# Softplus arguments in other slots and banks, and the last scan columns copied by VectorE, in a fused graph and Mamba kernel

**Profile.** The page is one execution under the profiler, slowest core; times in us unless marked ns, Lnnn a source line. Parts: engine busy times, 40 slices in busy tenths (PEclk is TensorE's granted clock), DMA queues, the critical chain, the costliest instruction groups (busy, mean ns, idle before and its releaser), DMA issues.

```text
span 4829.0 us, 86880 instructions
## 1 busy us (share of the span) xinstructions
PE 4376.5 (91%) x22400; PEld 3684.8 (76%) x22400; DVE 4096.5 (85%) x5136; ACT 3499.2 (72%) x9388; POOL 3822.3 (79%) x3211
## 2 busy tenths in 40 slices
PE   7999999999999999999999999999999999999865
PEld 6877777777777777777777777787777777777754
DVE  5048988898898889889888889888888988888898
ACT  2057877777787777778777778777777877777785
POOL 1048888888888888888888888888888888888887
PEclk9999999999999999999999999999999999999975
DMA  6443433344343334433333433333343433334200
GB/s 229 164 147 116 138 115 114 120 131 137 116 130 119 110 123 136 137 116 126 122 110 116 144 129 124 122 119 114 119 145 122 129 119 114 117 125 145 90 1 5
DMA packets 311109, 585.93 MB, mean 121 GB/s; under 512 B 34736, under 2 KB 34992, under 8 KB 309968
## 3 DMA queue, kind: packets, MB, share of 16 engines
q1 hardware_dynamic: 310480, 578.99, 36.9%
HBM read 562.08 MB, written 16.78 MB: 120 GB/s over the span
## 4 chain that ended last, share of the span: by engine, by line
PE 56%; issue 13%; POOL 12%; DVE 9%; ACT 8%; DMA 1%; DVEq 1%; ACTq 0%; POOLq 0%; SPq 0%
PE g L1060 20%; PE y L1080 9%; POOL bx L453 9%; PE m L1163 6%; PE m L1118 6%; PE m L1190 6%; DVE hx L846 5%; ACT hx L599 2%; PE m L1208 2%; DVE pr L855 2%; ACT bc L726 2%; POOL pr L468 2%; PE m L1223 1%; PE m L1139 1%; PE m L1108 1%
## 5 line engine op out<-in xcount | busy, mean ns | idle before, releaser
L846 DVE TENSOR_TENSOR_SCAN hx<-hx,bx 128x512 f32<-128x512 f32 x2048 | 2494.4, 1218 | 176.2 <-ACT hx L599 175.8
L453 POOL TENSOR_TENSOR bx<-du,bc 128x1024 f32<-128x1024 f32 x1024 | 2420.2, 2364 | 145.7 <-DVE hx L846 119.6
L1060 PE MATMUL g<-adj_sb,sup_sb 128*128 128x256 f32 x8192 | 1958.0, 386 | 2.1 <-DVE x1n L835 1.1
L599 ACT ACTIVATE hx<-delta,a_neg 128x256 f32<-128x256 f32 x4096 | 1789.6, 469 | 66.2
L1060 PEld LDWEIGHTS g<-adj_sb,sup_sb 128*128 128x128 f32 x8192 | 1529.7, 194 | 215.0 <-issue 20.9
L855 DVE TENSOR_TENSOR pr<-hx,bc 128x512 f32<-128x512 f32 x2048 | 1377.3, 673 | 79.8 <-PE y L1080 79.7
L1080 PE MATMUL y<-ident,pr 128*128 128x128 f32 x5632 | 798.5, 286 | 137.7 <-POOL pr L468 55.6
L1080 PEld LDWEIGHTS y<-ident,pr 128*128 128x128 f32 x5632 | 696.6, 148 | 251.4 <-POOL pr L468 79.6
L468 POOL TENSOR_TENSOR pr<-pr 128x512 f32<-128x512 f32 x640 | 821.7, 1284 | 9.6 <-DVE pr L855 9.4
L595 ACT ACTIVATE state<-hx 128x2 f32<-128x2 f32 x2044 | 336.3, 165 | 456.2 <-DVE pr L855 455.8
L1190 PE MATMUL m<-xc,wc 128*128 128x256 f32 x2048 | 485.9, 380 | 2.8 <-ACT delta L685 2.8
(11 more groups left out here) (96 smaller groups left out, 3154.2 us busy)
## 6 DMA issues: line engine op xcount, KB each, us to landing
adj_sb<-adj_g SPq DMA_DIRECT2D x1024, 256.0 KB, 2.8
sup_sb<-support SPq DMA_DIRECT2D x1024, 256.0 KB, 3.3
delta<-x_tok SPq DMA_DIRECT2D x16, 512.0 KB, 3.9
support<-ysb SPq DMA_DIRECT2D x16, 512.0 KB, 2.9
xin<-x_fm SPq DMA_DIRECT2D x32, 256.0 KB, 2.6
out<-ob SPq DMA_DIRECT2D x32, 256.0 KB, 2.0
bc<-w_in_t SPq DMA_DIRECT2D x2, 2048.0 KB, 11.2
bx<-w_out SPq DMA_DIRECT2D x2, 1024.0 KB, 9.4
```

Source lines behind the costliest of these rows:

```text
L453: pool.tensor_tensor(bx[:, k:k + 2, :].rearrange("p s (a t) -> p (s a) t", a=2), v, bc[:, 0, np_:np_ + 2, :].rearrange("p s (a t) -> p (s ...
L599: ins = act.activation(hx_bank[i % HX_RING][:, a * T:(a + 1) * T], delta[:, d, :], ACT.Exp, scale=a_neg[:, n:n + 1])
L846: dve.tensor_tensor_scan(hx, hx, bx[:, i % BX_RING, :], 0.0, ALU.mult, ALU.add).then_inc(scan_done, 1)
L1060: ins = pe.matmul(g_bank[:, f * T:(f + 1) * T], sup_sb[:, r % RING, kt % KL * F + f * P:kt % KL * F + (f + 1) * P], adj_sb[:, r % RING, kt ...
```

**Old kernel.**

- median of 3 runs: 4824.42 us
- profiled execution, its own time: 4830.82 us
- its span: 4829.0 us
- TensorE busy: 4376.5 us (91%)
- VectorE busy: 4096.5 us (85%)
- GpSimd busy: 3822.3 us (79%)
- ScalarE busy: 3499.2 us (72%)
- chain that ended last: PE 56%, issue 13%, POOL 12%, DVE 9%, ACT 8%
- 2400 to 2680 us (about two chunks): PE 258.90, DVE 247.71, POOL 235.28, ACT 213.19 us of 280

**Reference program.**

```python
x = x + adj @ (layernorm(x) @ gnn_weight) + gnn_bias       # adj: 8192 x 8192
h = layernorm(x) @ W_fc1.T + b_fc1                         # 512 wide
u, z = split(h @ W_in.T)                                   # 1024 channels each
u = silu(causal_conv(u, conv_w, taps=4) + conv_b)
dt, B, C = split(u @ W_xproj.T, [32, 48])
delta = softplus(dt @ W_dt.T + b_dt)                       # 1024 channels
# per channel and each of 16 states, along the 8192 tokens:
h_t = exp(delta_t * A) * h_(t-1) + delta_t * u_t * B_t
y_t = sum over the states of h_t * C_t
y = (y + u * D) * silu(z)
x = x + (y @ W_out.T) @ W_fc2.T + b_fc2
```

**Patch.** The softplus arguments (`dt_product` and ScalarE's read with the bias) get slots of their own, apart from the softplus, and other banks; several reads and pieces move by a slot or more; the copy of the last scan columns goes from ScalarE, ahead of the exponentials, to VectorE, behind the product. The waits follow the new order.

```diff
-DT_BANK = (0, 1, 1, 1)
-Y_BANK = (1, 0, 0, 0)
+DT_BANK = (0, 1, 1, 0)
+Y_BANK = (1, 0, 1, 0)
 O_BANK = 1
-AT_YBACK = (38, 39, 3, 6)
+AT_YBACK = (38, 39, 3, 5)
-AT_STORE = 13
+AT_STORE = 12
-AT_XN = 16
-AT_U = (18, 20, 23, 26)
+AT_XN = 17
+AT_HOLD = 14
+AT_U = (19, 20, 23, 26)
+AT_UREAD = (20, 22, 25, 28)
+AT_CREAD = (24, 27, 30, 33)
+AT_ZREAD = (31, 34, 36, 36)
-AT_XP = 42
-AT_XD = 46
-AT_SPLIT = 47
-AT_DT = (48, 1, 5, 15)
-AT_SP = (49, 2, 8, 17)
-AT_FIX = (52, 5, 11, 20)
-AT_ADD = (54, 7, 13, 22)
-BC_SEQ = sorted([(np_ + 55 + 3 * w, w, np_) for np_ in range(PAIRS) for w in range(2)])
+AT_XP = 43
+AT_XD = 47
+AT_SPLIT = 48
+AT_DT = (50, 51, 14, 17)
+AT_DTREAD = (51, 53, 15, 18)
+AT_SP = (51, 1, 16, 24)
+AT_FIX = (54, 4, 19, 27)
+AT_ADD = (56, 6, 21, 29)
+BC_SEQ = sorted([(np_ + 56 + 3 * w, w, np_) for np_ in range(PAIRS) for w in range(2)])
...
             def exps(s, h, i):
...
-                    act.wait_ge(pr_done, count(s, h, SLOTS, i - HX_RING + 1))
-                    dl, nl = divmod((i - HX_RING) % SLOTS, PAIRS)
-                    last = hx_bank[i % HX_RING][:, :].rearrange("p (a t) -> p a t", a=2)[:, :, T - 1]
-                    act.activation(state[:, dl, 2 * nl:2 * nl + 2], last, ACT.Copy).then_inc(st_done, 1)
                     act.wait_ge(st_done, count(s, h, SLOTS, i - HX_RING + 1))
...
-                if i == AT_MEAN:
+                if i == AT_HOLD:
...
-                    if i == AT_U[g] + 1:
+                    if i == AT_UREAD[g]:
...
+            def read_dt(s, h, g, i):
+                if i == AT_DTREAD[g]:
                     act.wait_ge(dt_mm, count(s, h, E // 2, g + 1))
                     for a in range(2):
                         e = 2 * g + a
                         act.activation(delta[:, e, :], m_bank[DT_BANK[g]][:, a * T:(a + 1) * T], ACT.Identity,
-                                       bias=cols[:, C_BDT + e:C_BDT + e + 1]).then_inc(sp_act, 1)
+                                       bias=cols[:, C_BDT + e:C_BDT + e + 1]).then_inc(x_read, 1)
...
             def unit_mult(s, h, i):
...
                 dve.tensor_tensor(pr[:, i % PR_RING, :], hx_bank[i % HX_RING][:, :], bc[:, 1, np_, :], ALU.mult).then_inc(pr_done, 1)
+                last = hx_bank[i % HX_RING][:, :].rearrange("p (a t) -> p a t", a=2)[:, :, T - 1]
+                dve.tensor_copy(state[:, d, 2 * np_:2 * np_ + 2], last).then_inc(st_done, 1)
...
-            def out_product(s, h, j, following=True):
-                pe.wait_ge(y_done, count(s, h, E // 2, j + 1))
-                if j == 0 and following:
-                    pe.wait_ge(sp_act, count(s, h, 3 * E, 3 * E + 14))
+            def out_product(s, h, j):
+                pe.wait_ge(y_done, count(s, h, E // 2, max(j + 1, 3)))
```

More of the change, by code:

```diff
@@ L293, in graph_mamba_program @@
         split = sem("split")
+        x_read = sem("x_read")
         sp_act = sem("sp_act")
@@ L487, in softplus @@
                     pool.wait_ge(sp_dve, count(s, h, E, 2 * g + 2))
-                    pool.wait_ge(sp_act, count(s, h, 3 * E, 6 * g + 6))
+                    pool.wait_ge(sp_act, count(s, h, 2 * E, 4 * g + 4))
                     pool.tensor_tensor(dl, dl, spl[:, :], ALU.add).then_inc(sp_pool, 1)
@@ L616, in pieces @@
                     if not (isinstance(s, int) and s == 0 and h == 0):
-                        act.wait_ge(sp_dve, count(s, h, E, -3))
+                        act.wait_ge(sp_dve, count(s, h, E, -5))
                     act.activation(sq[:, :, :], xc[:, :, :], ACT.Square).then_inc(ln_sq, 1)
@@ L636, in pieces @@
                                            bias=bcin[:, e:e + 1]).then_inc(u_raw, 1)
-                    if i == AT_C[g] + 1:
+                    if i == AT_CREAD[g]:
                         act.wait_ge(p_mm, count(s, h, GROUPS, G_C[g] + 1))
@@ L642, in pieces @@
                                            bias=cols[:, C_CONVB + e:C_CONVB + e + 1]).then_inc(u_conv, 1)
-                    if i == AT_Z[g] + 1:
+                    if i == AT_ZREAD[g]:
                         act.wait_ge(p_mm, count(s, h, GROUPS, G_Z[g] + 1))
@@ L672, in pieces @@
                                        scale=behind[:, n:n + 1]).then_inc(split, 1)
+                read_dt(s, h, 0, i)
+                read_dt(s, h, 1, i)
                 cut_off(s, h, 0, i)
                 softplus(s, h, 0, i)
-            def softplus(s, h, g, i):
-                if i == AT_SP[g]:
-                    c = count(s, h, 3 * E, 6 * g)
+            def read_dt(s, h, g, i):
+                if i == AT_DTREAD[g]:
                     act.wait_ge(dt_mm, count(s, h, E // 2, g + 1))
@@ L685, in softplus @@
                         act.activation(delta[:, e, :], m_bank[DT_BANK[g]][:, a * T:(a + 1) * T], ACT.Identity,
-                                       bias=cols[:, C_BDT + e:C_BDT + e + 1]).then_inc(sp_act, 1)
-                    act.wait_ge(sp_act, c + 2)
+                                       bias=cols[:, C_BDT + e:C_BDT + e + 1]).then_inc(x_read, 1)
+            def softplus(s, h, g, i):
+                if i == AT_SP[g]:
+                    c = count(s, h, 2 * E, 4 * g)
+                    act.wait_ge(x_read, count(s, h, E, 2 * g + 2))
                     again = not (isinstance(s, int) and s == 0 and h == 0 and g == 0)
@@ L692, in softplus @@
                     act.activation(spa[:, :], x2, ACT.Abs).then_inc(sp_act, 1)
-                    act.wait_ge(sp_act, c + 3)
+                    act.wait_ge(sp_act, c + 1)
                     act.activation(spa[:, :], spa[:, :], ACT.Exp, scale=-1.0).then_inc(sp_act, 1)
-                    act.wait_ge(sp_act, c + 4)
+                    act.wait_ge(sp_act, c + 2)
                     act.activation(spw[:, :], spa[:, :], ACT.Identity, bias=1.0).then_inc(sp_act, 1)
@@ L739, in chunk @@
                     for g in range(1, E // 2):
+                        if g > 1:
+                            read_dt(s, h, g, i)
                         cut_off(s, h, g, i)
@@ L897, in correct @@
             def correct(s, h, g):
-                dve.wait_ge(sp_act, count(s, h, 3 * E, 6 * g + 5))
+                dve.wait_ge(sp_act, count(s, h, 2 * E, 4 * g + 3))
                 dve.scalar_tensor_tensor(spw[:, :], spw[:, :], -1.0, spa[:, :], ALU.add,
@@ L1091, in turn_back @@
                     else:
-                        pe.wait_ge(sp_act, count(s, h, 3 * E, 3 * E - 4))
+                        pe.wait_ge(x_read, count(s, h, E, 6))
                 elif k == 1:
@@ L1096, in turn_back @@
                     else:
[L1097 to L1102, removed]
+                        pe.wait_ge(x_read, count(s, h, E, E))
+                elif following:
+                    pe.wait_ge(bc_done, count(s, h, 2 * PAIRS, 4 * PAIRS - 3 + k))
                 else:
-                    pe.wait_ge(y_done, count(s, h, E // 2, 3))
+                    pe.wait_ge(y_done, count(s, h, E // 2, 2))
                 for a in range(2):
@@ L1140, in pieces @@
                     ins.then_inc(p_mm, 1)
-                if i == AT_DT[0]:
-                    dt_product(s, h, 0)
+                for g in range(2):
+                    if i == AT_DT[g]:
+                        dt_product(s, h, g)
                 for g in range(E // 2):
@@ L1147, in pieces @@
                             if not (isinstance(s, int) and s == 0 and h == 0):
-                                pe.wait_ge(sp_act, count(s, h, 3 * E, -4))
+                                pe.wait_ge(x_read, count(s, h, E, -2))
+                        elif g == 1 and not (isinstance(s, int) and s == 0 and h == 0):
+                            pe.wait_ge(x_read, count(s, h, E, 0))
                         elif g > 1:
@@ L1192, in project, with dt_product @@
                 ins.then_inc(p_mm, 1)
-            def dt_product(s, h, g, before=True):
+            def dt_product(s, h, g, before=True, following=True):
                 if g == 0:
@@ L1199, in dt_product @@
                         pe.wait_ge(y_done, count(s, h, E // 2, -2))
[L1200 to L1205, removed]
+                elif g == 2:
+                    if before:
+                        pe.wait_ge(o_free, count(s, h, 1, 0))
+                    else:
+                        pe.wait_ge(bc_done, count(s, h, 2 * PAIRS, 2 * PAIRS - 1))
+                elif g == 3:
+                    if following:
+                        pe.wait_ge(ln_xn, count(s, h, 1, 2))
+                    else:
+                        pe.wait_ge(y_done, count(s, h, E // 2, 0))
                 for a in range(2):
@@ L1216, in spread @@
                     pe.wait_ge(split, count(s, h, SPLITS, SPLITS))
-                elif n == 1:
-                    pe.wait_ge(sp_act, count(s, h, 3 * E, 2))
-                else:
+                    pe.wait_ge(x_read, count(s, h, E, 4))
+                elif n > 1:
                     pe.wait_ge(bc_done, count(s, h, 2 * PAIRS, n - 1))
@@ L1228, in chunk @@
                 for i in range(SLOTS):
```

(6 more changed lines are left out.)

**Outcome.** The kernel now needs 2.3% less time.

The kernel takes 4713.01 us (median of 4 runs, 4710.74 to 4715.27) against 4825.96 us for the kernel before beside it: ratio 0.9766, 95% interval 0.975 to 0.9783. That is 113 us faster; the forecast was 49 us.

What follows compares the result with a forecast made beforehand. The prediction held that no engine alone sets the end: TensorE (92.5% busy) and VectorE (88.5%) run in step with ScalarE through rings. Its terms, -125 - 80 + 156 = -49 us, gave 4775 us, range 4685 to 4865.

Steps and rivals of the forecast that it cites:

- The output product's wait: TensorE's 124.6 us stand for ScalarE's read of group 2's arguments goes, VectorE's mean wait shrinking alike, counted once: -125 us.
- Relief of ScalarE: ScalarE loses 2044 small copies, 336.3 us, so VectorE's 175.8 us wait for exponentials shrinks: -80 us.
- The copies on VectorE: VectorE gets 2048 copies of 128x2, about 76 ns each after overlap: +156 us.
- The rival: Copies cost VectorE their full 156 ns, 319 us against 205 saved: about 4938 us; slower by over 0.2%, chance 0.27.
- The balance of the copies: Moving the copies from ScalarE to VectorE: 80 us off for exponentials against 156 us added, a cost of 76 us.
- The later reads and the later hold copy: Later reads of the input projections and later hold copy on ScalarE mostly move waits within it; no term in the sum.

Runs made afterwards that it cites:

- the smallest move: Kernel before with only the softplus arguments and softplus of groups 2 and 3, and group 2's turned-back y, moved; copies stay on ScalarE: 4596.9 us, ratio 0.9528.

**Why the prediction had the direction right and the size wrong.**

The main cause of the outcome is that the softplus arguments and the softplus of channel groups 2 and 3 left the slots ahead of the output product. Before, TensorE had made the arguments of group 2 in the bank that the output product needs and stood there until ScalarE, in a later slot, had read them; the mean product was behind it, and VectorE stood for the mean. With only that moved (and the turned-back y of group 2 in the bank that it frees), all else as before, the kernel took 4596.9 us against 4826.39 (ratio 0.9528): about 228 us. The rest of the change gave half of it back: all new slots and banks together, with the copies left on ScalarE, took 4654.64 us (0.9635), and with the copies on VectorE 4713.01 us (0.9766).

The prediction added -125 us for the output product, -80 us for ScalarE's relief and +156 us for the copies on VectorE, -49 us in all; measured were -113 us. Of these, the new slots and banks alone gave -176 us and the copies' move some +60 us (58 by the times, 63 by the ratios), where the sum had -125 and +76. Both errors go the same way. Point by point:

- **The output product's wait, 125 us counted once with the mean behind it: right cause, too small.** This is the step that failed. The prediction took the time for which TensorE stands as the whole worth of the wait, and put at nothing what TensorE loses on its work behind the stand. The granted clock was full ahead of a stand of 3.81 us, fell during it, and was 0.50 (1.2 GHz) over the first eight matmuls of the output product, which took 3.78 us where eight of that shape take 1.89. In the three kernels with this wait (before; the copies alone moved; the arguments put back) the output product's matmuls take 459 to 466 ns in the mean, in the four without it 381 or 382: 313.3 us before, 238.6 after, 75 us for this product alone. Over the whole kernel TensorE's work, the same 22400 matmuls, fell by 114 us with the smallest move and its idle time by 121; with all slots and banks, and the copies on ScalarE, by 78 and 98. So the idle time that went is near the 125 us of the sum or below it, and the shorter work is what the sum lacked. This is a balance: no run takes the stand away and leaves the clock low, so the two parts are not shown apart.
- **It could be read before the change.** Another product of the same shape (L1190) took 380 ns a matmul and the output product 466: 86 ns over 1024 matmuls, 88 us by this estimate, beside the 124.6 us of standing. The chain of work that ended last held the output product with 6% of the span, about 290 us, which points to its work, and not only its wait, as part of what set the end; after the change it is not among the lines of that chain.
- **VectorE's other waits do not explain the size.** With all slots moved and the copies on ScalarE, its waits for the turned-back y and for the variance fell by 38 and 37 us; with the smallest move, which gains more, they rose from 63.4 to 68.7 and from 40.3 to 47.8 us. What fell there were the waits for the mean (146.9 to 14.1 us) and for free product slots (79.8 to 3.2 us), and the idle time before the scan (176.2 to 139.4 us).
- **The reverse shows the cause too.** With the arguments of group 2, and the bank of y that goes with them, put back into the changed kernel, it took 4937.71 us, more by 4.5% of the time before, while the output product stood 136.6 us and took 307.4 us again.
- **Relief of ScalarE, 80 us: right.** VectorE's wait for exponentials fell from 175.8 to 85.3 us, and it was 165.7 us with the copies back on ScalarE and the slots new.
- **The copies on VectorE, 156 us: slightly too dear.** They show 144 ns and take up 0.06 us each, 123 us. The rival, that each would cost its full 156 ns, did not happen.
- **The balance of the copies was taken as a cost of 76 us, and this depended on the slots.** In the old slots the copies alone made 4823.04 us, 0.22% faster; in the new ones they cost 58 us (4713.01 against 4654.64). VectorE's idle time has to hold the 123 us: in front of the scan, the product, the skip, the two layer norm steps and the store it fell by 159 us in the old slots, and in the new ones only by 79 (305 to 226).
- **The later reads and the later hold copy "mostly move waits within ScalarE", as the prediction put it: half right.** The hold copy in its old slot changed nothing (4714.76 us). But the other moved slots are not neutral: with only the arguments and softplus of groups 2 and 3 moved the kernel is 1.1% of the time before faster than with all slots moved. In that pair VectorE's wait for free product slots is 3.2 against 76.9 us. TensorE's waits differ as well: it stands 40.4 us for the read of the convolution with all slots moved, which this change reads a slot later, against 0.5 us, and 92.5 us for the reads of B and C against 47.6. Which of the moved pieces brings these waits was not tried.
- **Left out of the sum: VectorE's softplus steps, 56 us longer.** The correction and the rectification took 231.8 us before and 287.5 us after.

What stays open: moving the softplus of these two groups and moving their arguments were not tried apart, except that putting back the arguments and the y bank, with the softplus left late, already cost more than the whole gain.

**What to carry to other kernels.**

When an engine stands at a shared bank, its price is the stand and what its work behind the stand loses. Look up the mean duration of the operation behind the wait and compare it with the same shape elsewhere: here 466 against 380 ns, and moving the work that made TensorE stand 125 us was worth 228 us. A buffer's last read should come before its next writer is due in program order; moving the pair to slots where the bank is idle is a change that needs no faster operation. Small operations moved to another engine cost their start-to-start distance, here 0.06 us where they show 0.144, and only idle time that they end there pays for them; so try such a move apart from the rescheduling that comes with it.

**What the runs showed of the hardware that was not expected.**

An operation of VectorE that reads two SBUF tiles took up to four times as long here when GpSimd was at work. VectorE's rectification step of the softplus (L919 after the change) took 665 ns at the least, 775 at the median and 2632 at the most. A timeline of 2485 to 2494 us of the changed kernel (start us, duration us) shows a long one:

```profile
2488.86 2.37 POOL L459 TENSOR_TENSOR bx<-du,bc 128x1024 f32<-128x1024 f32 x1
2489.16 2.62 DVE L919 SCALAR_TENSOR_TENSOR delta<-delta,spw 128x512 f32<-128x512 f32 x1
2491.37 0.46 POOL L466 TENSOR_TENSOR bx<-bx,h 128x4 f32<-128x4 f32 x1
2491.70 0.68 DVE L865 TENSOR_TENSOR pr<-hx,bc 128x512 f32<-128x512 f32 x1
2491.78 2.35 POOL L459 TENSOR_TENSOR bx<-du,bc 128x1024 f32<-128x1024 f32 x1
```

The long operation of VectorE begins 0.30 us into a GpSimd product and ends 0.55 us after that product's end (2488.86 + 2.37 = 2491.23; 2489.16 + 2.62 = 2491.78), a little under one short duration of its own, and GpSimd's next small step is long (0.46 us, mean 0.229) until VectorE is done. It is not one case: of the 128 rectifications 56 took over 900 ns, and each of them began while a product of GpSimd (L459) was running; of the 42 that took at most 700 ns one did. The product with C (L865), which reads one operand from PSUM, stays at 671 ns in the mean. The Trainium skill, page "SBUF — State Buffer", section "Who interferes with whom", says that a VectorE instruction with two SBUF inputs contends with a GpSimd instruction that reads SBUF, and that whichever comes first blocks the other; the trace agrees with that, in both directions, by the numbers above.

So the slot of such an operation has a price that its own line shows only as a longer mean: 698 ns for the rectification in the old slots, 1264 in the new ones, and 892 with only groups 2 and 3 moved. The correction, which also reads two SBUF tiles, went the other way: 1113, 982 and 1011 ns.
